# Masks of the last attention step by GpSimd selects, shared weight copies in between, and the second root of chunk 0 behind the last exponential

**Profile.** How to read it: one execution, slowest core, us unless ns; L and a number is a source line. 1 busy time by engine, 2 the same in 40 slices (tenths; PEclk the granted TensorE clock), 3 DMA queues, 4 the chain that set the end, 5 groups by cost and what they waited for, 6 DMA issues and landing times. The chain is left out here.

```text
span 798.9 us, 14133 instructions
## 1 busy us (share of the span) xinstructions
PE 744.3 (93%) x4450; PEld 475.6 (60%) x4450; DVE 471.5 (59%) x1169; ACT 382.6 (48%) x748; POOL 344.7 (43%) x439
## 2 busy tenths in 40 slices
PE   4999999979999999999999999899999599999996
PEld 3888887745445555545445443356656467777774
DVE  5635447765666666666666512749687734554376
ACT  4222222125666565666656654643567744444321
POOL 5700041383564757576655511204354533454432
PEclk9999999979999999999999999999999799999998
DMA  8854678670526698988987142262554338999386
GB/s 283 261 206 179 209 251 268 206 176 11 109 64 139 107 171 148 170 144 168 265 154 142 44 149 84 56 195 106 206 183 151 137 96 188 226 222 234 98 253 240
DMA packets 114533, 133.81 MB, mean 167 GB/s; under 512 B 58400, under 2 KB 75680, under 8 KB 113952
## 3 DMA queue, kind: packets, MB, share of 16 engines
q1 hardware_dynamic: 95664, 104.67, 48.3%
q0 software_dynamic: 16688, 21.84, 12.8%
q10 hardware_dynamic: 2112, 6.42, 2.6%
HBM read 84.59 MB, written 50.87 MB: 170 GB/s over the span
## 5 line engine op out<-in xcount | busy, mean ns | idle before, releaser
L1389 DVE CUSTOM_DVE_ANT_0 ps<-ps,alibi 128x1024 f32<-128x1024 f32 (+7 forms) x256 | 191.7, 777 | 108.8 <-PE ps L1809 80.7
L1170 ACT ACTIVATE probs<-ps,key_bias 128x512 f32<-128x512 f32 (+3 forms) x384 | 193.6, 584 | 124.4 <-PE ps L1900 112.1
L986 POOL TENSOR_SCALAR alibi<-rel_b,slp 128x256 f32<-128x256 f32 x128 | 117.1, 925 | 137.2 <-DVE xn_a L1363 69.3
L1926 PE MATMUL ps<-probs,ones 128*32 128x512 f32 (+3 forms) x768 | 145.6, 499 | 0.0
L1926 PE MATMUL ps<-probs,v_st 128*32 128x512 f32 (+3 forms) x672 | 126.2, 496 | 0.2 <-ACT raw L1190 0.2
L1809 PE MATMUL ps<-k_st,q_st 96*128 96x512 f32 (+3 forms) x288 | 96.0, 388 | 10.5 <-DVE rowmax L1389 9.3
L1809 PEld LDWEIGHTS ps<-k_st,q_st 96*128 96x128 f32 x288 | 47.7, 188 | 66.4 <-DVE rowmax L1389 48.6
L1010 POOL TENSOR_SCALAR_AFFINE_SELECT probs<-probs 128x256 f32<-128x256 f32 x112 | 45.3, 408 | 86.5 <-ACT probs L1170 84.3
L1900 PE MATMUL ps<-q_st,k_st 98*128 98x512 f32 (+3 forms) x288 | 78.3, 361 | 4.5 <-ACT probs L1170 3.8
L1092 POOL DMA_INDIRECT results_by_token<-ro,sent_t x46 | 45.8, 995 | 60.0 <-ACT ro L1285 32.9
L1926 PEld LDWEIGHTS ps<-probs,v_st 128*32 128x32 f32 x672 | 33.7, 109 | 58.7 <-issue 37.4
(11 more groups left out here) (194 smaller groups left out, 1313.2 us busy)
## 6 DMA issues: line engine op xcount, KB each, us to landing
qk_split<-qk_out SPq DMA_DIRECT2D x32, 512.0 KB, 4.2
q_st<-qk_split SPq DMA_DIRECT2D x36, 256.0 KB, 4.3
k_st<-qk_split SPq DMA_DIRECT2D x36, 256.0 KB, 6.5
w13r<-in_w POOLq DMA_DIRECT2D x16, 352.0 KB, 5.9
v_rows<-v_out SPq DMA_DIRECT2D x16, 256.0 KB, 2.2
attended<-raw SPq DMA_DIRECT2D x16, 256.0 KB, 3.3
att_c<-attended SPq DMA_DIRECT2D x4, 1024.0 KB, 7.6
rec_c<-one_over_sums SPq DMA_DIRECT2D x32, 128.0 KB, 4.9
```

What stands on the lines that cost most here:

```text
L986: pool.tensor_scalar(alibi[h % 2][:, cols], rel_b[:, cols], slp[:, it % GROUPS, h:h + 1], None, ALU.mult).then_inc(b_alibi, 1)
L1170: act.activation(probs[:, v % 4, e, 0:width], ps[:, score_bank(v, e), 0:width], ACT.Exp, bias=key_bias[it % 2][:, 2 * pair + e, j - 4 * qc ...
L1389: dve.tensor_tensor_reduce(scores, scores, alibi[h % 2][:, S - width:S], 1.0, -3e38, ALU.add, ALU.max, rowmax[:, h, i:i + 1]).then_inc(b_m ...
L1926: last = pe.matmul(ps[row:row + HD, VALUE_BANK, q0 - CH * qc:CH], lhsT, probs[:, v % 4, e, 0:width], start=j == 0, stop=j == 4 * qc + 3, t ...
```

**Timings so far.**

- time, median of 3 runs: 801.09 us (798.94 to 801.63)
- profiled execution, its own time: 800.69 us
- span of the profile: 798.9 us
- TensorE busy: 744.3 us (93%)
- VectorE, ScalarE, GpSimd busy: 471.5, 382.6, 344.7 us
- share of TensorE in the chain that ended last: 37%

**Reference program.**

```python
scores = einsum('bqhd,bkhd->bhqk', q, k) / 32 + slopes[:, None, None] * rel
scores = where(causal, scores, finfo.min)
out = einsum('bhqk,bkhd->bqhd', softmax(scores), v) @ w_proj + b_proj
x = x + layernorm(out)                       # two roots per chunk of 512 tokens:
x = x + layernorm(ffn(layernorm(x)))         # of layernorm(out), and of layernorm(x)
...
shared = (silu(xt @ sw1.T) * (xt @ sw3.T)) @ sw2.T   # sw1, sw3 split in a high and a low part
```

**Change tried.** The masks of the last step's diagonal units are taken by GpSimd's select too, and the mask matmuls go, with the mask's tile, its load and its wait. GpSimd's loop over batches now includes the last step; in it the two copies of shared weights stand at batches 4 and 5, the first two head groups of chunk 1 at batch 10, and the other two behind the last select. The second root of chunk 0 moves from ahead of unit 20 to behind the last exponential, ahead of the copy of the last values. The hunks that only drop the mask's tile, input, load and semaphore are left out here.

```diff
@@ -181,16 +180,12 @@
 
 
 PROJ_AT = [2, 3, 4, 5]
-ROOTS_AT = [14, 20]
+ROOTS_AT = [14]
 
 
 def diagonal(v):
     _, qc, j = SCORE_UNITS[v]
     return j >= 4 * qc
-
-
-def cut_apart(it, v):
-    return it < STEPS - 1 and diagonal(v)
 
 
 def cuts(it, v):
@@ -215,6 +210,8 @@
 WEIGHTS_AT = {3: 2, 4: 1, 9: 2, 10: 1}
 WEIGHTS_FROM = 2 * 12
 HEADS_AT = {78: (0,), 79: (1,), 82: (2, 3)}
+SPLITS_AT = {(STEPS - 1) * BATCHES + 4: (0,), (STEPS - 1) * BATCHES + 5: (1,)}
+NEXT_AT = {(STEPS - 1) * BATCHES + 10: (0, 1)}
 PIECES_AT = table_batches()
 
 
@@ -1003,7 +997,7 @@
             def cut(g, n):
 
                 it, v = divmod(2 * g + n, NS)
-                if not cut_apart(it, v):
+                if not diagonal(v):
                     return
                 wait_alone(pool, b_exp, (it * NS + v) * 2 + 2)
                 block = probs[:, v % 4, :, 0:P]
@@ -1039,14 +1033,14 @@
                     normalise_group(c, g)
 
             no_weight = pool.to_reg(0.0)
-            for g in range((STEPS - 1) * BATCHES):
+            for g in range(STEPS * BATCHES):
                 it, b = divmod(g, BATCHES)
                 if g:
                     for n in range(2):
                         cut(g - 1, n)
                 for piece in PIECES_AT[g]:
                     alibi_piece(*piece)
-                if b == BIASES_AT and it + 1 >= 2:
+                if b == BIASES_AT and 2 <= it + 1 < STEPS:
                     biases(it + 1)
                 if g >= WEIGHTS_FROM:
                     for _ in range(WEIGHTS_AT.get(b, 0)):
@@ -1054,12 +1048,15 @@
                             routed_weights()
                 for group in HEADS_AT.get(g, ()):
                     normalise_group(0, group)
+                for k in SPLITS_AT.get(g, ()):
+                    pool.wait_ge(c_sraw[k], 16)
+                    pool.tensor_copy(s13_hi[:, k, :, :], s13_raw[k][:, :, :]).then_inc(c_shi, 1)
+                for group in NEXT_AT.get(g, ()):
+                    normalise_group(1, group)
             for n in range(2):
-                cut((STEPS - 1) * BATCHES - 1, n)
-            for k in range(2):
-                pool.wait_ge(c_sraw[k], 16)
-                pool.tensor_copy(s13_hi[:, k, :, :], s13_raw[k][:, :, :]).then_inc(c_shi, 1)
-            normalise_heads(1)
+                cut(STEPS * BATCHES - 1, n)
+            for group in range(2, GROUPS):
+                normalise_group(1, group)
             pool.wait_ge(b_pv, STEPS * NS)
             for u in PLAN:
                 if u[0] == "heads":
@@ -1207,6 +1204,7 @@
                 act.wait_ge(v_stored[s], 16 * CHUNKS)
             for it in range(STEPS):
                 act_step(it)
+            root(2)
             copy_out(STEPS - 1, 3)
 
 
@@ -1887,7 +1885,6 @@
 
             pe.wait_ge(a_ev, 12 * CHUNKS)
             pe.wait_ge(consts_b, 1)
-            pe.wait_ge(mask_in, 16)
 
             def scores_of(it, v):
                 pair, qc, j = SCORE_UNITS[v]
@@ -1899,14 +1896,8 @@
                         pe.wait_ge(b_exp, (it * NS + v) * 2 + e - 3)
                     last = pe.matmul(ps[:, score_bank(v, e), 0:width],
                                      k_of(it)[0:98, h, j * P:(j + 1) * P],
-                                     q_of(it)[0:98, h, q0:q0 + width], start=True,
-                                     stop=not diagonal(v) or cut_apart(it, v))
-                    if not diagonal(v) or cut_apart(it, v):
-                        last.then_inc(b_st, 1)
-                if diagonal(v) and not cut_apart(it, v):
-                    for e in range(2):
-                        pe.matmul(ps[:, score_bank(v, e), 0:P], identb[:, :], future[:, :],
-                                  start=False, stop=True).then_inc(b_st, 1)
+                                     q_of(it)[0:98, h, q0:q0 + width], start=True, stop=True)
+                    last.then_inc(b_st, 1)
 
             def values_of(it, v):
                 pair, qc, j = SCORE_UNITS[v]
@@ -1915,7 +1906,7 @@
                 width = CH * (qc + 1) - q0
                 if j == 0 and 4 * it + g:
                     pe.wait_ge(b_raw, 4 * it + g)
-                if cut_apart(it, v):
+                if diagonal(v):
                     pe.wait_ge(b_cut, cuts(it, v))
                 for e in range(2):
                     pe.wait_ge(b_exp, (it * NS + v) * 2 + e + 1)
```

More of the change, by code:

```diff
@@ L97, in constants @@
         "ident": np.eye(P, dtype=np.float32),
-        "future": np.where(k > q, np.float32(MASKED), np.float32(0)),
         "lists": np.broadcast_to(listed(), (P, LISTED)).copy(),
@@ L322, in build @@
 def build(nc, x_in, wqkv, bqk, bv, wp, bp, gate, fold, w1, w3, w2, sw1, sw3, sw2, eb,
-          rel, pos, slp_in, ident_in, future_in, lists_in, upper_in, places_in, unsent_in, out):
+          rel, pos, slp_in, ident_in, lists_in, upper_in, places_in, unsent_in, out):
     ctx = ExitStack()
@@ L352, in build @@
         identb = place(ctx, "identb", [P, P], BF16)
-        future = place(ctx, "future", [P, P], BF16)
         upper = place(ctx, "upper", [P, P], BF16)
@@ L524, in build @@
         biases_in = sem("biases_in")
-        mask_in = sem("mask_in")
         upper_in_place = sem("upper_in_place")
@@ L946, in _ @@
         def _(pool):
-            pool.dma_start(future[:, :], future_in).then_inc(mask_in, 16)
             pool.dma_start(upper[:, :], upper_in).then_inc(upper_in_place, 16)
```

**Predicted.** Waits leaving TensorE idle at the last attention step's end were taken to bound the change: values 5 us earlier, but GpSimd releasing the projection at 511.1 against 515.42 leaves 4.3 us, so 796.8 us, between 794.6 and 799.8.

**Effect.** About level: a run takes 0.36% less time than it did.

| | before | after |
|---|---|---|
| time, median (15 runs each) | 800.82 us (798.45 to 804.66) | 798.45 us (795.54 to 799.78) |
| ratio of the times, 95% interval | | 0.9964 (0.9948 to 0.9979) |
| profiled execution, its own time | 800.69 us | 799.22 us |
| span of the profile | 798.9 us | 797.5 us |
| mean granted clock of TensorE, median of the runs | 0.978 (54 runs timed beside the experiments) | 0.975 |

The change made the kernel faster by 0.36%, 2.9 us of 801, with an interval from 1.7 to 4.2 us (2.4 us by the two medians). 4.3 us were forecast.

What follows compares the result with a forecast made beforehand.

Steps and rivals of the forecast that it cites:

- The pause of 4.06 us ahead of the last eight exponentials goes.: End of last attention step: ScalarE no longer holds these exponentials behind second root and table load; 4.06 us removed.
- The mask matmuls ahead of the first root are worth 1.0 us.: Last step, ten units ahead of the first root: dropping mask matmuls, 0.13 us for a unit, counted as 1.0 us.
- The selects cost TensorE nothing.: Between exponential and values: selects of 0.41 to 0.47 us charged only on GpSimd, as TensorE computes the next scores meanwhile.
- GpSimd's head products become the last releaser, at 511.1.: Ahead of chunk 1's projection: second pair follows the last select near 508.6, takes 2.51 us, ends after ScalarE's work.
- 4.3 us are won at the projection, and since TensorE is 93% busy the gain should last.: Projection of chunk 1 starts at 511.1 against 515.42; the 4.3 us should persist to the kernel's end.
- The root behind the exponentials delays only rows that are needed later.: Second root, end of last step: delays only normalised rows, which the transposes need after 7.13 us of projection.

**Why the forecast had the direction right and the size too large.**

The main cause of the gain is the second root's move, by what each part does alone. Moved alone, it makes the kernel 4.4 us faster (797.07 us, ratio 0.9945, interval 0.9929 to 0.9962), and the whole change shows no more than that (798.45 us, ratio 0.9964, 2.9 us). The other parts (masks by selects, copies in between, no mask load) with the root left in its place gain 1.8 us (798.62 us, ratio 0.9977, interval 0.9959 to 0.9995). So either part alone comes near the whole, and what the root's move adds to the others is not resolved. By their middle values the parts should give 6.2 us together, and they give 2.9. Most of the missing 3.3 us went to TensorE's granted clock, which falls behind two of its waits: with unread matmuls filling these the whole change takes 795.26 us, 5.6 us less than before (ratio 0.9930).

- *The pause of 4.06 us ahead of the last eight exponentials goes.* Right. They start at 504.46 instead of 509.70, of which 1.24 us is a lead that the kernel already had at the start of the step; no table load is left in between. The Trainium skill, page "ScalarE: Activation LUTs", section "What ACT_TABLE_LOAD costs", puts a switch of table sets at about 1283 ns plus about 1380 ns of drain, 2.66 us in all. The trace has the 1.28 us, but not the drain: the load starts at 493.85 and the root at 495.15, 1.30 us later. The measurement decides, and the pause was rightly costed from the rows.
- *The mask matmuls ahead of the first root are worth 1.0 us.* Right: that root's table load starts at 493.85 against 496.34, 2.49 us earlier, of which 1.24 us is the kernel's lead at the start of the step; 1.25 us remain.
- *The selects cost TensorE nothing.* Mostly right: the waits of 455 to 530 us in the kernel after have 1.2 us of TensorE's weight loads for selects, in three waits.
- *GpSimd's head products become the last releaser, at 511.1.* Right in place: TensorE waits 2.0 us for them, until 511.60. But the kernel was 1.24 us ahead when the step began, so within the step they are 1.7 us later than forecast. The exponentials they queue behind ran late: ScalarE waited 1.14 and 0.54 us for scores, where the forecast had none. The first of these is mostly the clock's: with the gaps filled it is 0.19 us. The second is not (0.56 us with the gaps filled).
- *4.3 us are won at the projection, and since TensorE is 93% busy the gain should last.* This is the step that failed. The sum counted the time at which the projection starts, not the clock it runs at. TensorE waited 1.59 us behind the first root and 2.0 us ahead of the projection, there for GpSimd. Both times the granted clock fell from 1.00 to 0.50, 1.2 GHz. The first fall makes the scores late, the second turns 7.13 us of projection into 8.80. The busy share of the whole kernel says nothing of these stretches. The length of the waits would not have told either: the kernel before waits 1.59 and 1.98 us here, and in its profile the clock stayed at 1.00.
- *The root behind the exponentials delays only rows that are needed later.* Right: the normalised rows are done at 513.25, the transposes start at 520.55.
- *What was not forecast.* Without the mask load the last x tile lands 1.3 us earlier in the profile after, and 1.24 us of that lead are there at the start of the step. With that load moved late and nothing else changed, the trace shows a like lead, but the time stays (ratio 1.0007, 0.9987 to 1.0027). So it is not shown to be part of the measured gain.

The clock as the reason is shown by the filled gaps: in the whole change the clock stays at 1.00 there, the projection takes 7.11 us and the time falls by another 2.7 us (ratios 0.9930 and 0.9964, intervals that overlap at their ends). For the most part the change brings this loss with it: the kernel before with its own gaps filled keeps its time (ratio 0.9998, 0.9979 to 1.0017). Over all runs the mean granted clock is 0.978 before, 0.979 with the root alone, 0.975 with the selects, with or without the root's move, and 0.980 with the whole change's gaps filled.

What stays open: the root moved alone does not gain from filled gaps (798.07 against 797.07 us), although the projection then starts at 511.78 instead of 513.60 in the profiles. Of that lead 1.1 us are gone by 601 us, as TensorE now waits 1.18 us for GpSimd's head products ahead of the last projection. The rest is lost between 600 and 650 us, at a granted clock of 0.86 against 0.90; why was not tried. Why the clock falls behind a wait in one kernel and not behind an equal one in another stays open as well. Nor is it settled whether the whole change is worse than the root alone, as their intervals overlap.

The Trainium skill, page "TensorE: Matmul & The Clock Gate", Part 1, says that the gate has two states, half and full pulses, set by how busy the engine has been recently, and that its timing is not tied to the kernel's start. The traces agree on the two levels (0.50 and 1.00). The second point fits 54 runs of the kernel before, the same program each time, whose mean clock goes from 0.974 to 0.984: the 16 with a mean clock up to 0.976 have a median of 802.5 us, the 11 from 0.981 on 799.6 us.

**What to carry to other kernels.**

When a change takes work or waits off other engines, look at what TensorE does in the windows of a few microseconds around the place: if it idles there before its next long stretch, price that stretch at half the clock as well as at full. Test the parts of a change alone, since what they gain need not add up: here 4.4 and 1.8 us gave 2.9. If the clock falls in a known gap, a few unread matmuls are a cheap probe of what the fall costs; here they were worth 2.7 us in one kernel and nothing in two others.

**What the runs showed of the hardware.**

- The length of a wait alone did not decide the clock's fall. Behind the first root TensorE waited 1.59 us in all five profiles without unread matmuls: the clock stayed at 1.00 in two (the kernel before, the mask load moved late) and fell to 0.50 in three (the whole change, the root alone, the root left at unit 20).
- A load of 32 KB on GpSimd's queue at the kernel's start can hold the last of four x tiles back: its statistics start at 7.66 us in the profile before, against 6.17 us with the load moved late. The delay varies: in two other profiles with the load at the start they begin at 6.98 and 7.00 us.
- Two selects that ran beside VectorE's addition of two SBUF tiles took 1.73 us, against 0.93 for two alone, and the addition took 4.00 us for four tiles against 3.38 before. This cost lay off the end's path here.
